# Four graph layers on one core: leaky ReLU split between ScalarE and TensorE, a third score tile sent by DMA transposes, copies and norms moved between engines

## The chip, the cores and the metric

One core of a Trainium2 chip runs the kernel. The metric is the device time of one execution in microseconds. Engines in the profile: PE (TensorE, matmuls), PEld (its weight loads), DVE (VectorE), ACT (ScalarE), POOL (GpSimd) and SP (SyncE, which here only issues DMAs).

## What is computed

The reference is a chain of four graph layers on `x` (16 graphs, 512 nodes, 64 features) with one adjacency matrix `adj` (512 x 512), each followed by a residual sum and a layer norm over the features:

```python
x = layernorm(x + L0(x))   # twice: relu(adj @ z @ W)
x = layernorm(x + L1(x))   # graph attention, 8 heads and an output head
x = layernorm(x + L2(x))   # sum of adj powers times weights, + bias
x = layernorm(x + L3(x))   # x @ W_self + adj @ x @ W_nb + bias

def gat_layer(x, graph, W, b):
    h = x @ W
    s = einsum('bnd,bmd->bnm', h, h) * graph
    s = where(s == 0.0, NEG_INF, s)
    a = softmax(s, axis=2)
    return einsum('bnm,bmd->bnd', a, h) + b
heads = vmap(lambda W, b: gat_layer(flow_x, graph, W, b))(Wh, bh)
x = leaky_relu(concat of the heads, negative_slope=0.01)
out = leaky_relu(gat_layer(x, graph, W_out, b_out), negative_slope=0.01)
```

The attention layer holds most of the time: 16 graphs x 8 heads of 512 x 512 scores, then 16 graphs of 512 x 512 scores for the output head.

## The kernel before, in words

**Units and tiles.** The attention runs over 72 units. A unit is a pair `e = 0, 1` of score matrices: 64 units for the heads (eight heads of a graph are four units, `u % 4`), and 8 for the output layer (two graphs each). A unit has `NB = 4` tiles, `l = 4 u + i`, of 128 rows x 512 columns for each of the two matrices. The two matrices lie in the two halves of TensorE's rows or columns (`tile_position`).

**Stages of a tile.** `scores` (PE, L1234 and L1244): the mask and three fp16 products into two PSUM banks. `scale_max` (DVE, L945): scores times adjacency from PSUM into a ring `E` of 8 tiles, with the maximum. `negate` (POOL, L480). `exps` (ACT, L640) with the row sum. `recip` (DVE, L956). `norm` (POOL, L486), two instructions. Then the tile must be turned (transposed) for the product with the values. Tiles 0 and 2 (`SENT`) are split into a high and a low fp16 half and turned by DMA (`send`, SP, L324, two transposes a tile): tile 0 by `high_0` (ACT, L649) and `low_0` (DVE, L925), tile 2 by `halves_2` (POOL, L496 and L499). Tiles 1 and 3 are turned by TensorE (`turn`, L1261, fp32) and copied from PSUM by `probs_low` (ACT, L657) and `probs_high` (DVE, L964).

**Stages of a unit.** `left` (PE, L1201 to L1203) makes the left side of the scores, `left_high` (ACT, L633) and `left_low` (DVE, L918) take it out. `times_values` (PE): an fp32 product for the turned tiles (L1279) and three fp16 products for the sent ones (L1288) into one PSUM bank. `u_high` (ACT, L662), `u_low` (DVE, L969). `head_out` (PE, L1300): times the head's weights. `cat_small` (ACT, L669) writes slope x (h + b) and `cat` (DVE, L976) takes max(h + b, that), which is the leaky ReLU; `add_h2` (PE, L1310) multiplies by the output layer's weights and sums over the heads of a graph; `keep_high` and `keep_low` take the sum out. Once a graph, POOL makes the values: `double` (L466 the fp16 high part, L468 the low part) and `values` (L474, an fp32 copy), and SP turns them (L315).

**What sets the order.** Each engine runs a list written out at build time. `slot` and `attention` put each operation of tile or unit at slot `first + LAG[name]`: the whole part is how many slots it lags, the fraction its place in the slot; the engines keep in step by semaphores alone. So a `LAG` changes an order on an engine, never the clock, and an instruction that waits holds up all that stand behind it on its engine. `wait_at_ends` waits only where the number is known at build time (here it always is).

**Around the attention.** Before it, layer 0: `turn_pair` (L1107), products `product` (L1112) and `a_rows` (L1143, one call is 12 matmuls of 512 columns), copies on ACT and DVE, and a layer norm in pieces (half `c`, block `i`): `ln_sum`, `ln_square`, `ln_var`, `ln_root`, `ln_inverse`, `ln_center`, `ln_scale`; which pieces are scaled on DVE and which on POOL is in `FAST`. The norm's pieces of the second half of layer 0 run inside units 1 to 4 (`later_*`), those of the attention's first half inside output units 4 and 5 (`early_*`). Behind the attention come layers 2 and 3 in the same manner. The loads of `x` are eight of 256 KB on SP, with the adjacency between them and the weights behind (L291 to L306).

## Time and profile before

| | |
|---|---|
| median of 3 runs | 1169.26 us (1168.3 to 1172.66) |
| profiled execution | 1165.15 us, its span 1163.4 us |
| mean granted TensorE clock | 0.98 |
| PE busy | 1019.5 us (88%), 10216 matmuls |
| DVE busy | 943.8 us (81%) |
| POOL busy | 860.8 us (74%) |
| ACT busy | 824.9 us (71%) |
| DMA transposes | 320 |

A busy share is a mean over stages with different limits. A matmul's end is modelled, so a busy PE is not PE at its peak. The gaps between two instructions of an engine aren't counted as busy. In a row of groups the columns are line, engine, operation, output<-input (partitions x elements, type), count, then busy us and mean ns of one, then the idle time before them and who ended it. In a timeline row they are start, duration, engine, line, operation, and in brackets the idle time before it and who ended it.

### The profile page before, as it was taken

How to read it: one execution, taken by the hardware profiler on the slowest of the kernel's cores; microseconds unless marked ns; L12 is line 12 of the kernel's file. 1: busy time of each engine (PE TensorE's matmuls, PEld its weight loads, DVE VectorE, ACT ScalarE, POOL GpSimd, SP SyncE). 2: the span in 40 equal slices, each digit the busy share in tenths (PEclk: the TensorE clock that was granted, in tenths of full speed). 3: DMA queues.
4: the chain of work that ended last, by engine and by line, in shares of the span. 5: the costliest groups of instructions: out<-in, count | busy, mean ns of one | idle time of the engine just before them, and what ended most of it. 6: DMA issues, size and time to landing. Idle time of an engine off the chain costs nothing.

```text
span 1163.4 us, 29101 instructions
## 1 busy us (share of the span) xinstructions
PE 1019.5 (88%) x10216; PEld 562.6 (48%) x10216; DVE 943.8 (81%) x2275; ACT 824.9 (71%) x1848; POOL 860.8 (74%) x1271
## 2 busy tenths in 40 slices
PE   6986888999999899899999999999899988579986
PEld 5542444445445444444444445454454555366544
DVE  3458988988889898898988989898899878767665
ACT  4346898888878787788887888788788777622322
POOL 3035878888888988889888888888888889921241
PEclk9998999999999999999999999999999999989998
DMA  6001344444443434434434434434434343200012
GB/s 149 1 10 44 76 78 87 96 88 95 89 92 83 101 87 92 97 83 93 100 83 101 92 83 95 95 82 96 101 75 101 83 74 74 64 10 1 1 28 46
DMA packets 343697, 88.02 MB, mean 76 GB/s; under 512 B 342016, under 2 KB 343040, under 8 KB 343552
## 3 DMA queue, kind: packets, MB, share of 16 engines
q1 hardware_dynamic: 343552, 86.16, 34.8%
q8 instruction: 82, 1.34, 0.5%
q14 instruction: 63, 0.52, 0.2%
HBM read 4.33 MB, written 2.10 MB: 6 GB/s over the span
## 4 chain that ended last, share of the span: by engine, by line
PE 34%; DVE 22%; POOL 20%; issue 11%; ACT 11%; SPq 1%; DVEq 0%; DMA 0%; ACTq 0%; POOLq 0%
POOL arena L486 11%; PE PS L1143 7%; ACT arena L640 7%; DVE arena L945 6%; DVE arena L976 5%; PE PS L1279 5%; PE PS L1244 4%; PE PS L1310 4%; POOL arena L499 4%; PE PS L1112 4%; PE PS L1261 3%; PE PS L1288 3%; PE PS L1234 3%; POOL negm L480 2%; POOL arena L496 2%
## 5 line engine op out<-in xcount | busy, mean ns | idle before, releaser
L640 ACT ACTIVATE arena<-arena,negm 128x512 f32<-128x512 f32 x576 | 409.2, 713 | 154.5 <-POOL negm L480 152.1
L486 POOL TENSOR_SCALAR arena<-arena,rinv 128x512 f32<-128x512 f32 x576 | 426.9, 741 | 82.8 <-DVE rinv L956 41.0
L945 DVE CUSTOM_DVE_ANT_0 arena<-PS,ADJX 128x512 f32<-128x512 f32 x576 | 372.2, 684 | 1.2 <-issue 0.6
L1244 PE MATMUL PS<-arena 64*128 64x512 f16 x1728 | 237.9, 381 | 0.0
L1234 PE MATMUL PS<-MASK,IM 64*128 64x512 bf16 x1152 | 175.1, 382 | 34.7 <-DVE mx L945 33.2
L499 POOL TENSOR_TENSOR arena<-arena 128x512 f16<-128x512 f32 x144 | 165.0, 1166 | 5.8
L1279 PE MATMUL PS<-arena 128*64 128x256 f32 x1152 | 141.9, 388 | 11.3 <-DVE arena L932 6.3
L1244 PEld LDWEIGHTS PS<-arena 64*128 64x128 f16 x1728 | 86.5, 95 | 103.5 <-issue 4.5
L480 POOL TENSOR_TENSOR negm<-zero,mx 128x2 f32<-128x2 f32 x288 | 98.4, 342 | 40.2 <-DVE mx L945 19.2
L1261 PEld LDWEIGHTS PS<-ident,arena 64*128 64x128 f32 x2304 | 84.3, 140 | 87.7 <-issue 87.7
L1261 PE MATMUL PS<-ident,arena 64*128 64x64 f32 x2304 | 103.4, 230 | 15.7 <-POOL arena L486 15.6
L1279 PEld LDWEIGHTS PS<-arena 128*64 128x64 f32 x1152 | 79.4, 138 | 71.8 <-issue 42.9
L640 ACT ACTIVATION_READ_ACCUMULATOR arena<-arena,negm 128x1 f32 x576 | 109.1, 189 | 0.0
L1288 PE MATMUL PS<-arena 128*64 128x256 f16 x1728 | 106.9, 273 | 0.0
L1143 PE MATMUL PS<-arena,ATh 128*128 128x512 f16 x320 | 96.4, 383 | 9.9 <-DVE arena L757 9.9
L964 DVE COPY arena<-PS 128x512 f32<-128x512 f32 x144 | 98.7, 685 | 6.4 <-PE PS L1261 6.0
L1288 PEld LDWEIGHTS PS<-arena 128*64 128x64 f16 x1728 | 96.1, 110 | 11.9 <-issue 0.4
L925 DVE TENSOR_TENSOR arena<-arena 128x1024 f16<-128x1024 f32 x72 | 96.6, 1342 | 0.8 <-ACT arena L649 0.8
L976 DVE SCALAR_TENSOR_TENSOR arena<-PS,bhP,arena 128x512 f32<-128x512 f32 x128 | 90.2, 746 | 3.0 <-ACT arena L669 1.1
L657 ACT ACTIVATE arena<-PS 128x512 f32<-128x512 f32 x144 | 84.2, 584 | 7.9 <-PE PS L1261 5.7
L1234 PEld LDWEIGHTS PS<-MASK,IM 64*128 64x128 bf16 x1152 | 45.7, 96 | 88.2 <-DVE mx L945 67.1
L956 DVE RECIPROCAL rinv<-rsum 128x2 f32<-128x2 f32 x288 | 46.7, 162 | 51.1 <-PE PS L1244 39.0
(136 smaller groups left out, 1467.7 us busy)
## 6 DMA issues: line engine op xcount, KB each, us to landing
arena<-arena SPq DMA_TRANSPOSE x320, 2.8
X<-in_x_dram SPq DMA_DIRECT2D x8, 256.0 KB, 4.9
out_dram<-X SPq DMA_DIRECT2D x8, 256.0 KB, 2.6
arena<-in_adj_dram SPq DMA_DIRECT2D x1, 1024.0 KB, 8.3
arena<-in_L_gnn_Wh_dram SPq DMA_DIRECT2D x2, 256.0 KB, 3.4
arena<-in_L_gnn_W_out_dram SPq DMA_DIRECT2D x1, 256.0 KB, 3.5
arena<-in_L_gnn_weight_dram SPq DMA_DIRECT2D x2, 80.0 KB, 3.0
arena<-in_L_gnn_net_params_dram SPq DMA_DIRECT2D x2, 32.0 KB, 2.4
```

What stands on the lines that cost most here:

```text
L480: pool.tensor_tensor(negm[:, r, :], zero[:, :], mx[:, r, :], ALU.subtract).then_inc(S["s_neg"], 1)
L486: last = pool.tensor_scalar(E[:, r, e, :], E[:, r, e, :], rinv[:, r, e:e + 1], P_SCALE, ALU.mult, ALU.mult)
L499: last = pool.tensor_tensor(P16[:, u % 2, 1, 1, e, :], E[:, r, e, :], P16[:, u % 2, 1, 0, e, :], ALU.subtract)
L640: last = act.activation(E[:, r, e, :], E[:, r, e, :], ACT.Exp, bias=negm[:, r, e:e + 1], accum_out=rsum[:, r, e:e + 1])
L945: dve.tensor_tensor_reduce(out=E[:, r, e, :], in0=scores_of(l)[e], in1=ADJX[:, l % NB, :], scale=1.0, scalar=-3.0e38, op0=ALU.mult, op1=AL ...
L976: dve.scalar_tensor_tensor(C32[:, u % 2, e, :], product_of(u)[e], bhP[:, h:h + 1], CS[:, e, :], ALU.add, ALU.max).then_inc(S["c_sb"], 1)
L1143: last = pe.matmul(of_bank(m), left[:, j, P * i:P * i + P], right[:, q, j, halfc(c)], start=(k == 0), stop=(k == 3 * NB - 1))
L1234: pe.matmul(bS[e], IM[r, F - F * h:F - F * h + P], MASK[r, i, h, :], start=(h == 0), stop=False, tile_position=(F * e, 0))
L1244: last = pe.matmul(bS[e], left_part[r, u % 2, block], right, start=False, stop=(way == 2), tile_position=(F * e, 0))
L1261: last = pe.transpose(turned(h)[:, j, e, :], E[rows, r, e, P * j:P * j + P], ident[rows, rows], tile_position=(F * h, 0))
L1279: pe.matmul(columns[HALF_ROWS[e], 1], v, PT[:, u % 2, e, j], start=(j == 0), stop=(j == NB - 1), tile_position=(0, F * e))
L1288: last = pe.matmul(columns[HALF_ROWS[e], 0], v, PT16[:, u % 2, part_p, e, j], start=(j == 0 and way == 0), stop=(j == NB - 1 and way == 2) ...
```

## The change

It does the following.

- **Leaky ReLU.** `cat` (DVE) and the scratch `CS` are gone. `rectify` (ACT) writes (1 - slope) x max(h + b, 0) with the scale in the activation, two instructions a unit as `cat_small` had. The slope's part, slope x (h + b), is linear, so it is added inside `add_h2`: six fp16 matmuls of 256 columns from U with mixed weights `MH`, `ML` = slope x W_head x W_out, and once a graph two one-row matmuls with the mixed bias `BR`. The mixed weights are made in front of the attention by 16 small matmuls, three ACT and three DVE instructions.
- **Third sent tile.** `SENT = (0, 1, 2)`: tile 1 is also split by ACT and DVE and sent by DMA; only tile 3 is turned by TensorE. `P16` has five slots in place of four; six transposes a unit for four. `halves_2` now waits for the product of the unit before (it waited for the one before that).
- **Left side.** `left` uses both halves of the array's rows, 256 columns each, into halves of the two banks that `turn` writes, and so waits for the copies out of them; the product's bank is free for the product alone.
- **Values of a graph.** The high half of XD is cast by ACT (`double_high`), the copy XF is gone (the product reads X), the low half stays on POOL. `negate` is a tensor_scalar by -1.
- **Norms.** The `later_*` pieces run at units 2, 5, 8, 11 (sums, centring, squares, variances) and 14, 16, 18, 20 (inverse, scale) with one square root for all four; the `early_*` ones end one unit later, with one root.
- **Layer 0.** Its last two `a_rows` run in slots 0 and 4 of the attention (`late_rows`), into banks of their own.
- **Loads.** `x` comes in 16 loads of one graph each on SP, and the first transposes wait for two of them; the adjacency and the weights are issued by ACT, in front of its first copy.
- **Order.** All `LAG` values are new; several `wait_at_ends` became `wait`.

```diff
-    "left": 1.85, "scores": 4.05, "turn": 8.0, "times_values": 12.35, "add_h2": 14.8,
-    "head_out": 13.3, "rows": 11.0,
-    "later_square": 1.4, "later_root": 12.45, "early_square": 17.35, "early_root": 18.45, "high_0": 8.25, "left_high": 2.45, "exps": 5.5, "probs_low": 7.8, "u_high": 12.55,
-    "cat_small": 13.65, "keep_high": 15.45, "rows_sb": 11.1,
-    "later_sum": 1.25, "later_var": 2.75, "later_inverse": 15.7, "early_sum": 15.5, "early_var": 18.2, "early_inverse": 18.45, "low_0": 9.4, "rows_low": 12.05, "left_low": 3.05, "recip": 7.05, "scale_max": 5.3, "probs_high": 8.9, "u_low": 13.5,
-    "cat": 14.55, "keep_low": 16.45, "take_out": 14.35, "leaky": 18.0,
-    "columns": 7.25, "send": 16.45,
-    "later_center": 17.7, "later_scale": 10.35, "early_center": 15.6, "early_scale": 19.2, "halves_2": 7.7, "double": 0.05, "values": 2.45, "negate": 5.55, "norm": 7.45, "add_x": 18.85,
+    "late_rows": 0.05, "left": 0.75, "scores": 3.4, "turn": 7.35, "times_values": 11.85, "add_h2": 13.55,
+    "head_out": 13.0, "rows": 9.4,
+    "later_square": 10.15, "later_root": 9.1, "early_square": 17.15, "early_root": 17.55, "double_high": 0.25, "late_relu": 0.7, "high_part": 8.35, "left_high": 1.5, "exps": 5.7, "probs_low": 8.55, "u_high": 13.1,
+    "rectify": 13.6, "keep_high": 14.7, "rows_sb": 10.4,
+    "later_sum": 5.0, "later_var": 12.15, "later_inverse": 19.2, "early_sum": 17.0, "early_var": 17.9, "early_inverse": 18.8, "low_part": 9.55, "rows_low": 11.75, "left_low": 2.65, "recip": 7.5, "scale_max": 5.55, "probs_high": 9.35, "u_low": 13.8,
+    "keep_low": 16.75, "take_out": 15.3, "leaky": 17.1,
+    "columns": 3.6, "send": 12.35,
+    "later_center": 12.55, "later_scale": 11.6, "early_center": 17.6, "early_scale": 21.9, "halves_2": 8.1, "double_low": 1.8, "negate": 6.05, "norm": 8.0, "add_x": 20.15,
...
-SENT = (0, 2)
+SENT = (0, 1, 2)
+SLOTS = 5
+LATER = (2, 5, 8, 11)
+LATER_ENDS = (14, 16, 18, 20)
...
+            for b in range(B):
+                sp.dma_start(X[:, :, F * b:F * b + F], x[b].rearrange("(i p) f -> p i f", p=P))\
+                    .then_inc(S[X_LOADED[b // 2]], 16)
...
-                    pool.tensor_copy(XD[:, g, 0], both).then_inc(S["xdh"], 1)
-                pool.tensor_copy(XF[:, u // 4 % 2], of_graph(at, u)).then_inc(S["xf"], 1)
-                pool.tensor_tensor(negm[:, r, :], zero[:, :], mx[:, r, :], ALU.subtract).then_inc(S["s_neg"], 1)
+                pool.tensor_scalar(negm[:, r, :], mx[:, r, :], -1.0, None, ALU.mult).then_inc(S["s_neg"], 1)
...
+                    act.activation(XD[:, g, 0], twice_graph(b), ACT.Copy).then_inc(S["xdh"], 1)
...
-                if i == SENT[0]:
+                if i in SENT[:2]:
                     wait(act, "av_ps", at.ubase + u - 1)
                     wait(act, "s_norm", at.base + l + 1)
-                    act.activation(P16[:, u % 2, 0, 0], E[:, l % RING], ACT.Copy).then_inc(S["b0_hi"], 1)
+                    act.activation(sent(at, u, i)[:, 0], E[:, l % RING], ACT.Copy).then_inc(S["b_hi"], 1)
...
-                    act.activation(CS[:, e, :], product_of(u)[e], ACT.Identity, bias=bhS[:, h:h + 1], scale=SLOPE)\
-                        .then_inc(S["c_small"], 1)
+                    act.activation(C32[:, u % 2, e, :], product_of(u)[e], ACT.Relu, bias=bhP[:, h:h + 1],
+                                   scale=(1.0 - SLOPE) * M_SCALE).then_inc(S["c_sb"], 1)
...
-                    dve.tensor_tensor(P16[:, u % 2, 0, 1], E[:, l % RING], P16[:, u % 2, 0, 0], ALU.subtract)\
-                        .then_inc(S["b0_lo"], 1)
+                    dve.tensor_tensor(parts[:, 1], E[:, l % RING], parts[:, 0], ALU.subtract).then_inc(S["b_lo"], 1)
...
+                for way in range(3):
+                    for e in (0, 1):
+                        m = slice(N // 2 * e, N // 2 * e + N // 2)
+                        last = pe.matmul(bH[HALF_ROWS[e], m], (ML if way == 1 else MH)[:, p, :],
+                                         (UL if way == 2 else UH)[:, u % 2, m], start=False, stop=(p == 3 and way == 2),
+                                         tile_position=(0, F * e))
```

## Rows read from the trace of the kernel before

**Rows 1.** Stretches by engine: us, busy (instructions), clock, DMA share, GB/s.

```profile
104.70:203.30 98.60, 81.16 (x854) 42.99 (x856) 86.34 (x222) 81.92 (x173) 79.03 (x112) 0.95 0.43 81
203.30:885.20 681.90, 632.23 (x6875) 325.90 (x6873) 600.76 (x1500) 555.74 (x1280) 601.65 (x865) 0.99 0.42 92
885.20:1014.10 128.90, 106.04 (x1227) 62.51 (x1223) 103.29 (x256) 95.59 (x217) 113.16 (x155) 0.99 0.37 75
```

**Rows 2.** Timeline of one unit, POOL, then VectorE.

```profile
560.65 2.50 POOL L486 TENSOR_SCALAR arena<-arena,rinv 128x512 f32<-128x512 f32 x2
...
570.77 1.46 POOL L486 TENSOR_SCALAR arena<-arena,rinv 128x512 f32<-128x512 f32 x2 [0.37 <-DVE rinv L956]
...
574.45 1.04 POOL L480 TENSOR_TENSOR negm<-zero,mx 128x2 f32<-128x2 f32 x1
...
561.43 1.24 DVE L925 TENSOR_TENSOR arena<-arena 128x1024 f16<-128x1024 f32 x1
```

**Rows 3.** What POOL waited for, 203 to 885 us: total, times, longest.

```profile
POOL arena L486 <- DVE rinv L956: 25.1, 57, 1.4
```

**Rows 4.** Groups by line, 400 to 640 us: busy, mean ns, idle before.

```profile
L640 ACT ACTIVATE arena<-arena,negm 128x512 f32<-128x512 f32 x156 | 110.7, 712 | 40.0 <-POOL negm L480 40.0
L486 POOL TENSOR_SCALAR arena<-arena,rinv 128x512 f32<-128x512 f32 x154 | 110.7, 719 | 19.1 <-DVE rinv L956 8.0
...
L1279 PE MATMUL PS<-arena 128*64 128x256 f32 x314 | 38.2, 385 | 0.0
L1288 PE MATMUL PS<-arena 128*64 128x256 f16 x480 | 29.6, 273 | 0.0
...
L480 POOL TENSOR_TENSOR negm<-zero,mx 128x2 f32<-128x2 f32 x78 | 28.8, 369 | 5.9
L1261 PE MATMUL PS<-ident,arena 64*128 64x64 f32 x624 | 27.7, 228 | 0.0
L925 DVE TENSOR_TENSOR arena<-arena 128x1024 f16<-128x1024 f32 x20 | 27.0, 1352 | 0.0
...
L649 ACT ACTIVATE arena<-arena 128x1024 f16<-128x1024 f32 x20 | 20.9, 1044 | 0.0
...
L969 DVE TENSOR_TENSOR arena<-PS,arena 128x512 f16<-128x512 f32 x20 | 13.8, 691 | 16.5 <-ACT arena L662 16.0
```

**Rows 5.** Two POOL lines over the whole span: ns min/median/max.

```profile
L486 POOL TENSOR_SCALAR arena<-arena,rinv x576: 691/692/1775, 95.8 to 1018.7; 128x512 f32<-128x512 f32 x192
...
L480 POOL TENSOR_TENSOR negm<-zero,mx x288: 193/195/1225, 92.9 to 1011.1; 128x2 f32<-128x2 f32 x144
```

**Rows 6.** The two copies of a graph on POOL, whole span.

```profile
L466 POOL CAST arena<-X x16: 605/609/611, 80.1 to 831.0; 128x512 f16<-128x512 f32 x16
...
L474 POOL COPY arena<-X x16: 392/396/397, 81.9 to 842.3; 128x256 f32<-128x256 f32 x16
```

**Rows 7.** Transposes on SP, 240 to 840 us; the page's time to landing.

```profile
L324 SPq DMA_TRANSPOSE arena<-arena x194: 1231/1232/1729, 239.9 to 838.4; - x194
...
arena<-arena SPq DMA_TRANSPOSE x320, 2.8
```

**Rows 8.** Timeline of POOL in the first unit.

```profile
99.82 1.77 POOL L486 TENSOR_SCALAR arena<-arena,rinv 128x512 f32<-128x512 f32 x2
```

**Rows 9.** Timeline of POOL at the end of the output layer.

```profile
1001.91 0.20 POOL L436 TENSOR_TENSOR arena<-arena 128x8 f32<-128x8 f32 x1
...
1005.17 1.47 POOL L444 TENSOR_TENSOR X<-arena 128x512 f32<-128x512 f32 x1
```

**Rows 10.** Timeline of the start: SP, ScalarE, TensorE, SP.

```profile
5.31 1.22 SPq L295 DMA_DIRECT2D arena<-in_adj_dram  x1
...
10.58 0.60 ACT L549 ACTIVATE arena<-PS 128x512 f32<-128x512 f32 x1 [8.58 <-PE PS L1107]
...
17.85 0.52 PE L1107 MATMUL PS<-ident,X 128*128 128x128 f32 x3 [0.35 <-DMA X<-in_x_dram]
...
19.93 0.62 SPq L303 DMA_DIRECT2D arena<-in_L_gnn_W_out_dram  x1
```

More of the change, by code:

```diff
@@ L75 @@
 BLOCKS_LANDED = ("b_even", "b_odd")
-SENT = (0, 2)
+SENT = (0, 1, 2)
+SLOTS = 5
+X_LOADED = ["ld_x%d" % p for p in range(PAIRS)]
+LATER = (2, 5, 8, 11)
+LATER_ENDS = (14, 16, 18, 20)
 UNIT_STEPS = NB * UNITS
@@ L208, in __init__ @@
                 self.base = STEPS * it if self.heads else STEPS * (B // 2)
-                self.half = STEPS // 2 * it if self.heads else STEPS // 2 * (B // 2)
                 self.twice = 2 * STEPS * it if self.heads else 2 * STEPS * (B // 2)
@@ L1181, in _ @@
             a_rows(1, 0, 3)
-            p_half(1, 1)
-            for i in range(NB):
-                a_rows(1, 1, i)
+            pe.wait_ge(S["ld_b"], LD_B)
+            pe.wait_ge(S["wo"], 1)
+            pe.wait_ge(S["g_lo"], 2)
+            for h in range(H):
+                last = pe.matmul(PS[0:1, 7, 0:F], bhT[:, h:h + 1], WO[:, h, :], start=(h == 0), stop=(h == H - 1))
+            last.then_inc(S["mix_ps"], 1)
+            p_half(1, 1)
+            for h in range(H):
+                last = pe.matmul(PS[:, 6, F * h:F * h + F], WT[:, h, :], WO[:, h, :], start=True, stop=True)
+            last.then_inc(S["mix_ps"], 1)
+            a_rows(1, 1, 0)
+            a_rows(1, 1, 1)
             pe.wait_ge(S["bd_ready"], 10)
-            pe.wait_ge(S["g_lo"], 2)
-            pe.wait_ge(S["wo"], 1)
+            pe.wait_ge(S["mix_lo"], 3)
             pe.wait_ge(S["wd"], 4)
@@ L1191, in _, with late_rows @@
             pe.wait_ge(S["q_done"], 2 * PAIRS)
-            AV_AHEAD = before("times_values", "left")
-            assert before("rows", "left") == AV_AHEAD and LAG["rows"] < LAG["times_values"]
+            assert LAG["times_values"] - NB < LAG["rows"] < LAG["times_values"]
+            def late_rows(at, u):
+                if at.ubase + u < 2:
+                    a_rows(1, 1, 2 + u)
             def left(at, u):
                 g = u // 4 % 2
-                wait(pe, "u_lo", at.ubase + u - AV_AHEAD)
+                wait(pe, "p_low", at.ubase + turned_before(u))
+                wait(pe, "p_high", at.ubase + turned_before(u))
@@ L1206, in sum_h2 @@
+                last.then_inc(S["y_ps"], 1)
             def sum_h2(at, u):
-                wait(pe, "u_lo", at.ubase + u - AV_AHEAD)
+                wait(pe, "p_low", at.ubase + turned_before(u))
+                wait(pe, "p_high", at.ubase + turned_before(u))
                 wait(pe, "h2_sb", 2 * u + 2)
-                for e in (0, 1):
-                    unit = IE[:, F - F * e:F - F * e + P]
-                    pe.matmul(bU, unit, H2h[:, 2 * u + e, :], start=(e == 0), stop=False)
-                    last = pe.matmul(bU, unit, H2l[:, 2 * u + e, :], start=False, stop=(e == 1))
+                for half in (0, 1):
+                    m = slice(N // 2 * half, N // 2 * half + N // 2)
+                    for e in (0, 1):
+                        unit = IE[:, F - F * e:F - F * e + P]
+                        pe.matmul(halves_of_left[:, half, :], unit, H2h[:, 2 * u + e, m], start=(e == 0), stop=False)
+                        last = pe.matmul(halves_of_left[:, half, :], unit, H2l[:, 2 * u + e, m], start=False, stop=(e == 1))
@@ L1250, in turn @@
                     return
-                k = at.half + l // 2
+                k = at.ubase + l // NB
                 r = l % RING
+                wait(pe, "y_lo", capped(at.ubase + lefts_before(l), UNITS))
                 wait(pe, "p_low", k)
@@ L1307, in add_h2 @@
                     wait(pe, "h2_sb", at.graph(u))
+                if at.ubase + u == 0:
+                    wait(pe, "am_ev", LATE[0] + 1)
                 wait(pe, "c_sb", at.ctwice + 2 * u + 2)
                 for e in (0, 1):
[L1310 to L1311 removed]
+                    pe.matmul(bH[HALF_ROWS[e]], WO[:, 2 * p + e, :], C32[:, u % 2, e, :], start=(p == 0), stop=False,
+                              tile_position=(0, F * e))
+                if p == 0:
+                    for k in (0, 1):
+                        pe.matmul(bH[HALF_ROWS[0]], BR[0:1, k, :], ones[0:1, :], start=False, stop=False,
+                                  tile_position=(0, 0))
+                for way in range(3):
+                    for e in (0, 1):
+                        m = slice(N // 2 * e, N // 2 * e + N // 2)
+                        last = pe.matmul(bH[HALF_ROWS[e], m], (ML if way == 1 else MH)[:, p, :],
+                                         (UL if way == 2 else UH)[:, u % 2, m], start=False, stop=(p == 3 and way == 2),
+                                         tile_position=(0, F * e))
                 last.then_inc(S["h2_ps"], 1)
             def rows(at, u):
[L1315 removed]
+                wait(pe, "u_lo", at.ubase + u)
                 for e in (0, 1):
```

340 lines of the change are left out of this document (178 added, 162 removed).

## The prediction

> **What bounds the kernel now.** I read the profile in this order: busy shares, the span cut into stretches, the groups of one calm stretch, who waited on GpSimd (POOL), and last the timeline of one unit. A unit is two heads of one graph (four tiles of scores); 64 units of heads are followed by 8 of the output layer.
>
> The stretches show that nearly all the time is one steady run. From the third-tile cast of unit 7 to that of unit 62, 55 units take 681.9 us, 12.40 us each; the seven units before take 98.6 us (14.1 each) and the nine behind 128.9 us (14.3 each) [rows 1]. In the steady stretch no engine stands out by busy time: TensorE 632, POOL 602, VectorE 601, ScalarE 556 of 682 us [rows 1]. Busy time alone does not decide, because POOL loses some 0.07 to 0.10 us between any two instructions, which isn't counted (the pair of norms at 570.77 takes 1.46 us for two of 0.69) [rows 2, 5]. So I ask instead how long POOL really waited: in the whole steady stretch 25.1 us, on VectorE's reciprocal, 57 times, under 4% of it [rows 3]. ScalarE waited 40.0 us in 240 us for POOL's negation, 17% [rows 4]. TensorE is second: busy for 93% by records whose ends are modelled. POOL is therefore the first bound, TensorE and VectorE are close behind, and ScalarE has room.
>
> **What holds POOL up.** In the timeline the VectorE subtraction that makes the low half of a sent tile (line 925, both inputs and the output in SBUF) stops POOL. A pair of norms takes 2.50 us beside it where 1.46 is usual, 1.04 more; a negation of 0.195 us takes 1.04, 0.85 more [rows 2, 5]. The means of the calm stretch, which has 20 such subtractions, say the same: the 78 negations cost 0.369 against 0.195 us (13.6 us more), the 154 norms 0.719 against 0.692 (4.2 more), together 17.8 us, 0.89 us for each subtraction [rows 4, 5]. VectorE's other large operations of a unit (line 945, line 976), which have an input in PSUM, lie beside norms of the usual length. The Trainium skill, page "SBUF — State Buffer", in its reading of the port diagram, calls the port pair of VectorE and GpSimd an exclusive lock, which a VectorE instruction with two SBUF inputs holds to its end; by that rule each subtraction would cost POOL its whole length, 1.35 us, and the sum below would be some 29 us more. The row has only 0.85 to 1.04, and I go by the row.
>
> **The change, part by part, against the profiled execution.** That run took 1165.15 us, its span 1163.4; the median of the runs shown is 1169.26, 4.1 more, so 4.1 is added at the end.
>
> 1. A second tile of each unit is sent by DMA. Per unit VectorE gets one more 128x1024 subtraction of the kind above. If POOL has no slack, that is 0.89 us a unit: 55 x 0.89 = +49 us in the steady stretch. Bounds: 0 if it always fell in a wait of POOL's, 1.04 if it always met a norm. I take 0.89, since POOL's waits are few.
> 2. POOL loses the two copies per graph (the cast into XD and the copy into XF): 0.61 + 0.40 + two gaps of 0.08 = 1.17 us [rows 6]. The 55 units hold some 14 graphs: -16 us. The low half of XD stays. Its negation becomes a one-input operation on two columns; nothing in the trace shows that form, the nearest POOL rows (0.19 us) let me take 0, ends -0.05 and +0.05 us each, at most 12 us either way over 220 of them.
> 3. POOL's waits shrink, as everybody else is less loaded. Of 25.1 us some 20 are above a usual gap. I take 13 of them gone (-13), ends 0 and -20.
>    Steady stretch: 49 - 16 - 13 = **+20 us**, 12.76 us a unit.
> 4. TensorE: half of the fp32 transposes go (27.7 us in 19.5 units, so -0.7 a unit), half of the fp32 product's columns (38.2, so -1.0), the fp16 product grows by half (29.6, so +0.8); the projection uses both halves of the array (-0.3), six new fp16 matmuls of 256 columns for the slope's part cost a quarter of what line 1288 costs (+0.4) [rows 4]. Two matmuls of one row per graph add 0.1. Together -0.8 us a unit. Costed at nothing for the end: POOL is the cover. If POOL were not the bound, the gain would be up to 0.8 x 64 = 51 us.
> 5. VectorE: two leaky steps and one copy from PSUM, 128x512 each, go; one subtraction of 1.35 comes [rows 4]. It is relieved a little; nothing on the path. But a subtraction that meets the two long POOL subtractions of a sent tile may itself be held up by one of them.
> 6. ScalarE: one more 128x1024 cast (1.04 us) a unit and one cast a graph of half that width, one PSUM copy less [rows 4]. The positive part replaces the leaky step's small half, same size and source, so 0. Some +0.6 us a unit, hidden in the 2 us a unit that ScalarE waits for POOL. The new thing is the order: behind the wait for TensorE's head product stand both positive parts, and only then the exponentials. If the cover goes, up to 0.6 x 64 = 38 us.
> 7. SP: six transposes a unit for four. One takes 1.23 us of SP, and lands 2.8 us after issue [rows 7]; with the graph's two, 6.5 x 1.23 = 8.0 of 12.8 us, still free. The DMA share goes from 0.42 to some 0.6 [rows 1]. The send now stands behind a wait for the product of the unit before the last; what is queued behind it is only the next send. POOL's third tile now waits for the previous unit's product, which lies some 2 slots back: 0, and what is behind that wait is every negation and norm, so a late product would be paid in full.
> 8. The first units. The norm of the second half of the graphs loaded units 1 to 4 with its sums, centrings and scalings on VectorE and a root (with its table loads) on ScalarE. Spread over units 2 to 20 with one root, these units should run at POOL's pace: 7 x 12.76 = 89.3 us, plus a stop of POOL for each of 12 VectorE operations with two SBUF inputs (a pair of norms took 1.77 for 1.46 us beside one, so 0.31 each, +4 [rows 2, 8]): 93 for 98.6, **-5 us**; ends -12 and 0.
> 9. The output layer and the drain: 9 x 0.89 = +8, for POOL has no wait at all there. The two newton chains and scalings that POOL did between the last norms, from 1001.91 to 1006.64, move behind them: -4.7 [rows 9]. **+3 us**; ends -4 and +8.
> 10. The start: the first transposes wait for two loads of one graph each in place of four loads of eight graphs, and ScalarE's first copy of them starts at 10.58 us now; the second half's transposes waited 0.35 us for their loads at 17.85, so the bytes are nearly the limit [rows 10]. Ten issues (the matrix and the weights) move to ScalarE's queue, ahead of its first copy, which had 8.58 us of idle time before it [rows 10]. The price of an issue there is not in the trace; on SP the adjacency's took 1.22 and the last weight's 0.62 us, so ten take some 6.8 us and fit into that idle time [rows 10]. The mixed weights add 16 small matmuls and a chain ScalarE-VectorE of some 2 us in front of the attention, against which one block of 2.6 us is put off into it. **-3 us**; ends -5 and +3.
>
> Sum: 20 - 5 + 3 - 3 = +15. 1165.15 + 15 + 4.1 = **1185 us** (rounded), 1.3% slower. With the ends: the low one 49 - 16 - 20 = +13, -12, -4, -5, so -8: 1161; the high one 33, 0, 8, 3, so +44: 1213.
>
> **The rivals.**
> A, faster: the added subtraction costs POOL little. For it: POOL's 25.1 us of waits come just before norms, after the reciprocal, and VectorE's subtraction moves in the order, so it could fall there; the relief of TensorE and VectorE is real. Against it: both fixed places in the timeline hit POOL, and POOL has hardly any wait to give. If each costs 0.45 us: 25 - 16 - 20 = -11, first units -12, drain -1, start -3: -27, **1142 us**. It decides below 0.65 us each: the sum without the added stops is +15 - 63 = -48 us (the stops: 71 x 0.89 = 63), and 48 / 71 is 0.68.
> B, no change: the stops cost what I say, but POOL's waits vanish wholly and start, first units and drain give near their ends: 13 - 9 - 2 - 4 = -2, **1167 us**.
> C, much slower: ScalarE's order makes the next bound. It waits for the product, the head product waits for VectorE's low half of U, and the exponentials stand behind the positive parts; the norm on POOL then waits for its reciprocal. VectorE already waited 16.0 us in 19.5 units on ScalarE there [rows 4], and one scores step less now lies between the product and the head product, so an added 0.4 us (a POOL wait of today, 0.37 [rows 2]) each unit is plausible: 0.4 x 71 = +28, **1213 us**. Against it: ScalarE has 2 us a unit free. That sent tiles land late would look the same from outside and is part of this case.
> That the change would not do what it says I give nothing: the operations are counted from the code.
>
> **How the numbers follow.** Mine 0.45, A 0.24, B 0.16, C 0.15. About 0.5% (5.8 us, to 1163.4 and 1175.1) can be told from no change. Faster: A, and a quarter of B: 0.28. Same: most of the rest of B and a little of mine: 0.13. Slower: 0.59. The likeliest case alone spans 1173 to 1198. The range takes in B and C up to 1210, and A's upper part down to 1148; outside are the better half of A and the worse part of C, 2 in 10. A count of the unknown operations' bounds (1161 to 1213) lies within it but for 3 us.
>
> **What would show it.** Right: POOL busy over 90% of the steady stretch with waits under 3%; a steady unit of 12.6 to 12.9 us; negations and norms with a stretched one for every line-925 kind subtraction, twice a unit; TensorE's busy share down to some 83%; ScalarE's idle time still on POOL's negation. A: stretched POOL operations without longer units, and POOL waiting less than 1%. C: POOL's wait for the reciprocal over 5%, behind ScalarE's positive parts or late landings. Wrong outright: a steady unit below 12.2 us, which means that POOL was not the bound or that the stops are not paid; or the start or drain moving by over 10 us.

## The result and the profile after

The changed kernel takes 1234.94 us (median of 4 runs, 1226.7 to 1238.51) against 1168.78 us (1167.66 to 1172.66) for the kernel before beside it: ratio 1.0552, interval 1.0528 to 1.0577. The forecast was 1185 us. The direction was right; the loss of 66 us is more than four times the +15 us of the sum. The profiled execution took 1238.51 us, its span 1236.7.

The same stretches as in [rows 1], cut at the third-tile cast of units 0, 7, 62 and 71 (now line 510). Columns: stretch, its us, busy us of PE, PEld, DVE, ACT, POOL, granted clock, DMA share, GB/s.

```profile
112.70:213.50 100.80, 79.28 (x814) 42.02 (x814) 80.58 (x193) 76.20 (x166) 83.48 (x108) 0.93 0.64 117
213.50:957.90 744.40, 616.98 (x6504) 322.68 (x6506) 598.94 (x1418) 596.81 (x1295) 647.04 (x839) 0.98 0.70 122
957.90:1088.60 130.70, 105.58 (x1150) 63.53 (x1146) 109.78 (x249) 98.68 (x215) 115.96 (x144) 0.93 0.62 111
```

The 55 steady units cost 62.5 us more (13.53 us each for 12.40), the start 8.0, the first seven units 2.2, the output units 1.8; the rest is 1.2 shorter: 73.3 in all, between the spans of the two profiled executions (66 between the medians). TensorE is busy for 83% of the steady stretch, as forecast. POOL is busy for 87%, not over 90.

One unit of the changed kernel and the start of the next, POOL and VectorE. Columns: start, duration, engine, line, operation, and in brackets the idle time before it.

```profile
562.38 1.50 DVE L975 TENSOR_TENSOR arena<-arena 128x1024 f16<-128x1024 f32 x1
562.89 1.06 POOL L493 TENSOR_SCALAR negm<-mx 128x2 f32<-128x2 f32 x1
565.02 2.28 POOL L513 TENSOR_TENSOR arena<-arena 128x512 f16<-128x512 f32 x2
566.55 1.83 DVE L975 TENSOR_TENSOR arena<-arena 128x1024 f16<-128x1024 f32 x1
567.40 2.31 POOL L499 TENSOR_SCALAR arena<-arena,rinv 128x512 f32<-128x512 f32 x2
...
572.15 1.46 POOL L499 TENSOR_SCALAR arena<-arena,rinv 128x512 f32<-128x512 f32 x2 [0.30 <-DVE rinv L1005]
...
579.15 3.26 POOL L513 TENSOR_TENSOR arena<-arena 128x512 f16<-128x512 f32 x2
579.93 1.46 DVE L975 TENSOR_TENSOR arena<-arena 128x1024 f16<-128x1024 f32 x1
```

There are two VectorE subtractions (L975) a unit, and each meets a POOL instruction that takes 0.84 to 0.98 us more than its like: the negation 1.06 us for 0.22, the pair of norms 2.31 for 1.46, and, new, the pair of half subtractions of tile 2 (L513) 3.26 where the pair at 565.02 takes 2.28. The same in the groups of the calm stretch, 400 to 640 us (busy us, mean ns, idle before), and over the whole span (ns min/median/max):

```profile
L499 POOL TENSOR_SCALAR arena<-arena,rinv 128x512 f32<-128x512 f32 x144 | 108.4, 753 | 17.7 <-DVE rinv L1005 7.9
L975 DVE TENSOR_TENSOR arena<-arena 128x1024 f16<-128x1024 f32 x36 | 54.1, 1502 | 0.0
L513 POOL TENSOR_TENSOR arena<-arena 128x512 f16<-128x512 f32 x36 | 53.3, 1502 | 1.5
L493 POOL TENSOR_SCALAR negm<-mx 128x2 f32<-128x2 f32 x71 | 26.4, 371 | 6.2 <-DVE mx L994 0.3
```

```profile
L493 POOL TENSOR_SCALAR negm<-mx x288: 215/219/1086, 100.0 to 1082.6; 128x2 f32<-128x2 f32 x144
L513 POOL TENSOR_TENSOR arena<-arena x144: 1145/1158/2223, 113.9 to 1091.7; 128x512 f16<-128x512 f32 x144
L975 DVE TENSOR_TENSOR arena<-arena x144: 1204/1499/2178, 111.1 to 1088.8; 128x1024 f16<-128x1024 f32 x144
```

Against the usual lengths, POOL's norms are 8.8 us long in 18 units ((753 - 692) x 144), the negations 10.8 and the half subtractions 12.4: 1.78 us a unit. VectorE pays too: its subtraction has a median of 1499 ns here, 1280 before.

What waited for what, 204 to 930 us (us in all, times, longest), to be read beside [rows 3]:

```profile
PE PS L1319 <- POOL arena L499: 66.3, 51, 2.5
POOL arena L499 <- DVE rinv L1005: 30.6, 72, 1.8
PE PS L1347 <- DMA arena<-arena: 21.6, 18, 2.4
PE PS L1256 <- DMA arena<-arena: 8.5, 9, 1.4
POOL arena L510 <- PE PS L1347: 8.5, 6, 1.8
```

TensorE now stands 66 us in front of `turn` (L1319), waiting for POOL's norm; 22 us before the product (L1347) and 8.5 us before the left side (L1256) it waits for DMA transposes. (In the kernel before, no wait of TensorE's came to more than 19 us in the steady stretch.) SP's page row answers to [rows 7]:

```profile
arena<-arena SPq DMA_TRANSPOSE x464, 3.2
```

I counted every POOL instruction of the steady stretch in both traces, the part of it above its line's usual length, gaps up to 0.1 us, and idle time beyond that. Per unit, before and after: own work 10.15 and 10.00, stretching 0.91 and 1.84, gaps 0.97 and 1.05, waits 0.37 and 0.64; sums 12.40 and 13.53. POOL's waits are 4.7% of the unit; the prediction's sign of being right was under 3%.

The longest of TensorE's waits are paid a second time, by its clock. A wait of 2.40 us for transposes, and what the product behind it takes; then the same product in another unit; then the stretch from 305.50 with all engines (PE, PEld, DVE, ACT, POOL, clock, DMA share, GB/s):

```profile
304.99 3.51 PE L1347 MATMUL PS<-arena 128*64 128x384 f16 x24 [2.40 <-DMA arena<-arena]
...
575.06 2.14 PE L1347 MATMUL PS<-arena 128*64 128x384 f16 x24 [1.20 <-DMA arena<-arena]
...
305.50:309.00 3.50, 3.50 (x26) 1.69 (x22) 0.00 (x0) 0.40 (x1) 1.58 (x4) 0.51 0.85 161
```

For 3.5 us the granted clock is at the lower level, 1.2 GHz. The steady stretch holds eight such episodes, five behind a wait of 2.0 to 2.4 us for the norm and three behind one as long for transposes; the kernel before has two, each behind a wait of 1.57 us. The nine units with low clock are 14 us longer in all than full-clock units of the same place in their graph, the two of the kernel before 3 us: some 11 of the 62.5 us lie there, the waits themselves included.

The start of the changed kernel; the last rows answer to the copies of [rows 6]:

```profile
9.63 1.09 PE L1147 MATMUL PS<-ident,X 128*128 128x128 f32 x4 [9.63 <-DMA X<-in_x_dram]
...
13.01 1.11 PE L1147 MATMUL PS<-ident,X 128*128 128x128 f32 x4 [2.29 <-DMA X<-in_x_dram]
...
16.89 1.09 PE L1147 MATMUL PS<-ident,X 128*128 128x128 f32 x4 [1.07 <-DMA X<-in_x_dram]
```

```profile
89.97 0.61 ACT L666 ACTIVATE arena<-X 128x512 f16<-128x512 f32 x1
...
90.66 1.15 POOL L487 TENSOR_TENSOR arena<-X,arena 128x512 f16<-128x512 f32 x1 [4.35 <-ACT arena L666]
91.31 1.01 PE L1182 MATMUL PS<-arena,ATh 128*128 128x512 f16 x2 [3.03 <-issue]
```

TensorE waits twice more for the loads of x, 3.4 us, and the first graph's values, which POOL began at 80.12 before, begin at 89.97. Nine more traces of this kernel with later edits have the same 16 loads: their layer 0's last products begin at 79.7 to 82.7 us, this one's at 82.94. With the old loads (eight traces) they begin at 76.3 to 77.3.

### The profile page after: what moved, and what is told of

Its sections match the earlier page's. It is cut to its first block, busy times and chain, and to the rows that moved or that the text cites. A ratio compares the mean times of both kernels' runs of the same rounds, so it can differ in the third digit from the quotient of the medians.

```text
span 1236.7 us, 27932 instructions
## 1 busy us (share of the span) xinstructions
PE 1005.1 (81%) x9736; PEld 562.2 (45%) x9736; DVE 938.6 (76%) x2150; ACT 862.0 (70%) x1852; POOL 916.0 (74%) x1239
## 4 chain that ended last, share of the span: by engine, by line
POOL 33%; PE 24%; DVE 13%; issue 9%; ACT 8%; DMA 7%; SPq 5%; DVEq 0%; POOLq 0%; ACTq 0%
POOL arena L499 14%; POOL arena L513 11%; PE PS L1182 7%; DMA arena<-arena 6%; PE PS L1347 4%; ACT arena L678 4%; SPq L336 4%; PE PS L1152 4%; POOL arena L510 4%; POOL negm L493 4%; DVE arena L994 4%; DVE arena L975 3%; PE PS L1301 3%; PE PS L1319 2%; PE PS L1291 2%
## 5 line engine op out<-in xcount | busy, mean ns | idle before, releaser
L975 DVE TENSOR_TENSOR arena<-arena 128x1024 f16<-128x1024 f32 x144 | 219.5, 1524 | 0.1
L513 POOL TENSOR_TENSOR arena<-arena 128x512 f16<-128x512 f32 x144 | 213.3, 1502 | 6.2
L1347 PE MATMUL PS<-arena 128*64 128x384 f16 x1728 | 158.1, 334 | 23.7 <-DMA arena<-arena 23.7
L687 ACT ACTIVATE arena<-arena 128x1024 f16<-128x1024 f32 x144 | 150.6, 1046 | 0.0
L1319 PE MATMUL PS<-ident,arena 64*128 64x64 f32 x1152 | 55.1, 238 | 101.2 <-POOL arena L499 100.9
L493 POOL TENSOR_SCALAR negm<-mx 128x2 f32<-128x2 f32 x288 | 109.3, 380 | 36.3 <-DVE mx L994 12.4
L1347 PEld LDWEIGHTS PS<-arena 128*64 128x64 f16 x1728 | 99.8, 112 | 65.4 <-DMA arena<-arena 29.5
L1319 PEld LDWEIGHTS PS<-ident,arena 64*128 64x128 f32 x1152 | 46.7, 148 | 118.0 <-issue 118.0
L707 ACT ACTIVATE arena<-PS,bhP 128x512 f32<-128x512 f32 x128 | 80.9, 683 | 22.9 <-PE PS L1359 22.3
L1013 DVE COPY arena<-PS 128x512 f32<-128x512 f32 x72 | 49.8, 691 | 51.9 <-PE PS L1319 51.0
L510 POOL CAST arena<-arena 128x1024 f16<-128x1024 f32 x72 | 74.4, 1034 | 11.2 <-PE PS L1347 11.0
L1018 DVE TENSOR_TENSOR arena<-PS,arena 128x512 f16<-128x512 f32 x64 | 44.2, 691 | 42.4 <-ACT arena L700 41.0
```

The lines of the kernel that those rows point to most:

```text
L493: pool.tensor_scalar(negm[:, r, :], mx[:, r, :], -1.0, None, ALU.mult).then_inc(S["s_neg"], 1)
L513: last = pool.tensor_tensor(parts[:, 1, e, :], E[:, r, e, :], parts[:, 0, e, :], ALU.subtract)
L687: act.activation(sent(at, u, i)[:, 0], E[:, l % RING], ACT.Copy).then_inc(S["b_hi"], 1)
L975: dve.tensor_tensor(parts[:, 1], E[:, l % RING], parts[:, 0], ALU.subtract).then_inc(S["b_lo"], 1)
L1319: last = pe.transpose(turned(h)[:, j, e, :], E[rows, r, e, P * j:P * j + P], ident[rows, rows], tile_position=(F * h, 0))
L1347: last = pe.matmul(sent_columns[HALF_ROWS[e]], v, PT16[:, u % 2, part_p, e, j], start=(j == 0 and way == 0), stop=(j == NB - 1 and way == ...
```

## The experiments

Ratios are to the kernel before, run beside each, with 95% intervals. "Steady" is us per unit between the casts of unit 7 and 62. Edits are cut to their core.

**The added subtraction (point 1).** Two kernels change what VectorE does for tile 1 from unit 5 on, nothing else: `a_nosub1` copies two columns in place of the subtraction, `a_redsub1` sums over the tile. Both leave tile 1's low half of the probabilities out.

```diff
+                    if i == 1 and at.ubase + u >= 5:
+                        dve.tensor_copy(parts[:, 1, :, 0:1], parts[:, 0, :, 0:1]).then_inc(S["b_lo"], 1)
+                        return
```
```diff
+                        dve.reduce_sum(scr[:, :], E[:, l % RING], AX).then_inc(S["b_lo"], 1)
```

> From unit 5 on the low half of tile 1 is not subtracted (a two-column copy stands for it), so the sent low half is stale; DMAs unchanged. Stops theory: 67 subtractions of 0.93 us of stopped GpSimd go, and SP is no longer held behind the late low half: -60 to -75 us, about 1165 us. Rival (late transposes, or ScalarE's order, make the steady unit long): under -30 us.

> From unit 5 on the subtraction of tile 1's low half is replaced by a VectorE sum over the same 128x1024 tile, with one input, about 1.1 us: VectorE's time stays, the second SBUF input goes. Stops theory: nearly as fast as without the subtraction, within 15 us of it, GpSimd's stretched operations down to about 0.9 us a unit. Rival (VectorE's own time or the position of the operation counts, not the stop): within 15 us of the changed kernel.

Without it 1169.14 us, ratio 1.0018 (0.9999 to 1.0037); with a one-input sum over the same tile 1182.72 us, 1.0136 (1.0103 to 1.0169). The steady stretch of the second:

```profile
211.20:907.70 696.50, 613.00 (x6510) 309.42 (x6512) 572.97 (x1417) 598.24 (x1298) 596.71 (x840) 0.99 0.77 131
```

```profile
L977 DVE TENSOR_REDUCE scr<-arena x67: 1201/1215/1220, 185.8 to 1031.8; 128x2 f32<-128x1024 f32 x67
```

Both are as the stops theory had them. POOL's stretching is 0.9 us a unit in both, as before the change, and 1.84 with the subtraction. The sum keeps VectorE for 1.215 us and stops nobody. So the exchange costs 1234.94 - 1182.72 = 52 us for 67 subtractions, 0.78 us each (point 1 had 0.89); the stretching alone, 0.93 x 67, would be 62. VectorE's time costs another 14 us, which I had put at nothing.

The waits do not go with the stops. The steady stretch of `a_nosub1` (207.4 to 893.9 us), then that of `a_redsub1` (us in all, times, longest):

```profile
DVE rinv L1008 <- ACT arena L678: 75.0, 48, 3.4
POOL arena L499 <- DVE rinv L1008: 30.3, 84, 1.6
PE PS L1322 <- POOL arena L499: 20.2, 25, 1.6
```

```profile
POOL arena L500 <- DVE rinv L1009: 39.0, 87, 2.0
```

TensorE's wait for the norm falls from 65 to 20 us without the stop, and one episode of low clock is left, three with the sum. But POOL's wait for the reciprocal stays at 30 us, and is 39 with the sum. By the count from above POOL waits 0.51 us a unit in `a_nosub1` and 0.68 in `a_redsub1`, against 0.64 in the changed kernel and 0.37 before. The two kernels differ by 0.17 us a unit in these waits, 9 us: that is where VectorE's time is paid. The reciprocal itself now waits 75 us for ScalarE's exponentials (0.6 us in the kernel before).

**The third sent tile's transposes (points 7 and C).** Tile 1's two transposes are left out from unit 2 on (the product's wait counts two transposes a unit less).

```diff
-                if i in SENT:
+                if i in SENT and (i != 1 or at.ubase + u < 2):
```

> From unit 2 on tile 1 is split but its two transposes are not issued (the product reads a stale turned tile). DMA theory: TensorE's waits for landings (48 us over the steady stretch) go, and with them the 0.27 us a unit that GpSimd waits more than before: -15 to -30 us, about 1212 us. If only the stops count: under -5 us.

1226.91 us, 1.0509 (1.0476 to 1.0541): 8 us of the 66 between the medians, 5 by the ratios, whose intervals overlap. Both theories missed (-15 to -30 us, and under -5). Late landings cost little, if anything that these runs can tell.

**The order (C, and what the waits showed).** `a_turn` puts TensorE's turn behind the scores of its slot, `a_rect` ScalarE's positive parts behind the exponentials, `a_turn_rect` does both.

```diff
-    "turn": 7.35
+    "turn": 7.45
-    "rectify": 13.6
+    "rectify": 13.75
```

> The changed kernel with TensorE's turn of tile 3 behind the scores of its slot (7.45 for 7.35), since TensorE waited 66 us in it for GpSimd's norm with the scores queued behind. If this order makes GpSimd's extra wait (0.27 us a unit): -10 to -20 us. If the stops alone make the unit: within 5 us of the changed kernel.

> The changed kernel with ScalarE's two positive parts behind the exponentials of their slot (13.75 for 13.6). Case C of the prediction (the exponentials stand behind the positive parts and the reciprocal comes late): -10 to -20 us. Stops theory: within 5 us of the changed kernel.

> The changed kernel with both order edits: TensorE's turn behind the scores of its slot, and the positive parts behind the exponentials. If the two waits are separate links the gains add: 1219 - 6 = about 1213 us, ratio to before 1.040. If both uncover the same wait: 1219, ratio 1.046. Either way the stops of POOL stay (1.84 us a unit), so it can't come near 1170.

`a_turn`: 1219.07 us, 1.0465 (1.044 to 1.0491), steady 13.20; `a_rect`: 1229.06, 1.055 (1.0535 to 1.0566), steady 13.41; both: 1225.99, 1.0514 (1.0496 to 1.0532), steady 13.36. The turn's place costs 16 us between the medians, 10 by the ratios; the positive parts' place 6, or nothing by the ratios. With the turn moved, moving the positive parts too makes it 7 us slower, which neither theory had. The waits of `a_turn`, 204 to 930 us:

```profile
PE PS L1347 <- DMA arena<-arena: 19.1, 19, 2.1
PE PS L1319 <- POOL arena L499: 18.1, 32, 1.3
...
PE PS L1256 <- DMA arena<-arena: 13.4, 10, 2.3
POOL arena L499 <- DVE rinv L1005: 12.4, 25, 1.7
```

TensorE's wait for the norm falls from 66.3 to 18.1 us, and POOL's for the reciprocal from 30.6 to 12.4: the scores that stood behind the waiting turn come earlier, and with them the next exponentials and reciprocals. POOL's waits are 0.29 us a unit. Two episodes of low clock are left of eight: 13 of the 18.5 us that the steady stretch gained in this trace are in the units with such episodes.

Is the turn's place bad by itself? The same edit without tile 1's subtraction:

> The changed kernel without the subtraction of tile 1's low half from unit 5 on (that part of the probabilities is left out), and with TensorE's turn behind the scores. If the turn's place costs by itself, it gains here as it did in the changed kernel: 1169 - 16 = about 1153 us, ratio 0.987. If the turn's place only hurts because the stopped POOL makes its norms late, nothing is left to gain: 1165 to 1170, ratio 1.00.

1168.11 us, 1.0017 (1.0002 to 1.0032), the same as without the edit, with one episode of low clock in both. So the order costs only where the subtraction is there: it is worth 1234.94 - 1169.14 = 66 us with the turn ahead of the scores, and 1219.07 - 1168.11 = 51 behind them. The second is less than the 62 us that POOL is stretched, as POOL's waits then fall from 0.53 to 0.29 us a unit. That the stop and not VectorE's time makes the order matter is likely, as TensorE's wait for the norm is 18 us with the sum, but the sum was not run with the turn moved.

**The loads (point 10).** `a_oldloads` gives the changed kernel the loads of before: eight of x and all others on SP, and the first transposes wait for four.

> The changed kernel with the loads and their order of before (x in eight loads on SP, adjacency and weights on SP behind them). The two traces put the start 8.0 us later (first third-tile cast at 112.7 against 104.7 us). Theory: the adjacency and the weights, now in flight beside x, delay the x loads, and that is all of it: some 8 us less than the changed kernel, about 1227 us. Rival: the mixed weights in front of the attention hold up the start; then 2 us or less come back.

1234.92 us, 1.057 (1.0523 to 1.0616): no gain in the medians, though in the trace unit 0's cast comes at 107.9 for 112.7 and the span is 1230.4. The runs of both kernels spread over 11 us, so 5 us are not told apart. (The spread goes with the granted clock: the changed kernel's fastest run had 0.972 over the whole execution, the others 0.964 to 0.966.) What stands are the traces: layer 0's last products began at 77.29 with the old loads and at 82.94 with the new, and no trace with the new loads has them as early as any with the old.

**The copies and norms alone (points 2 and 8).** In the kernel before: the high half of XD by ScalarE, XF gone. The first try moved SP's graph transposes too, as the change does:

```diff
-    "columns": 7.25, "double": 0.05
+    "columns": 3.6, "double": 1.05, "double_high": 0.25
-                    pool.tensor_copy(XD[:, g, 0], both).then_inc(S["xdh"], 1)
+                    act.activation(XD[:, g, 0], both, ACT.Copy).then_inc(S["xdh"], 1)
-                    wait(pe, "xf", at.graph(u) + 1)
```

> The kernel before with one part of the change: the high half of XD is cast by ScalarE, the fp32 copy XF is gone (the product reads X). Theory (GpSimd is the bound of before, point 2 of the sum): 1.17 us a graph come back, -16 to -18 us, about 1150 us. Rival (another loop of waits sets the pace, so that GpSimd's relief turns into GpSimd's waits): under -6 us.

> The kernel before with the copies moved as in b_copies and the norms inside the attention spread as in the change (sums at units 2, 5, 8, 11, inverses at 14 to 20, one root a half; the early ones end a unit later). Theory (points 8 and 9): another -5 to -12 us against b_copies. Rival (the norms' VectorE operations stop GpSimd wherever they stand): within 3 us of b_copies.

1340.51 us (1.1495, 1.1467 to 1.1523) and, with the norms spread, 1350.31 (1.1588, 1.1571 to 1.1606). This is no test of the copies: with `send` left in its old place, a graph's transposes stood ahead of finished sends on SP, waiting for values not yet made.

```profile
PE PS L1296 <- DMA arena<-arena: 136.4, 13, 10.9
```

(What TensorE waited for, 204 to 1000 us: us in all, times, longest.) The product waited up to 11 us once a graph. With "columns" back at 7.25 and "double" at 0.6:

> The kernel before with only the copies of a graph moved: XD's high half is cast by ScalarE, the copy XF is gone and the product reads X; the graph's two transposes stay in SP's old place, behind the sends, which the earlier try with these copies had changed too. Theory (POOL is the bound, term 2): 16 graphs x 1.17 us less on POOL, 1148 to 1155 us, ratio 0.983 to 0.990, the graph's unit about 1 us shorter than 13.3. Rival 1 (only half arrives, as in the changed kernel, where the negation and the gaps ate the rest): about 1160. Rival 2 (ScalarE's cast ahead of exponentials costs what POOL gains): 1165 or more.

> As the run before it, with the change's spreading of the norms added: the second half's norm at units 2, 5, 8, 11 and 14 to 20 with one root, the attention's first half's one with one root. Theory (term 8): the first seven units shorten by 5 us and nothing else moves, so 5 us below the run before it. Rival (in the changed kernel the first seven units did not shorten: the VectorE steps with two SBUF inputs at units 2 to 20 stop POOL and the steady stretch pays): no difference, or up to 4 us more.

1182.76 us (1.0144, 1.0117 to 1.0171) and 1192.58 (1.0219, 1.0195 to 1.0243): the first in the range of its second rival, the second beyond all that was expected. POOL's own work fell by 0.23 us a unit, as forecast, but its waits doubled (0.73 for 0.37) and the graph's unit grew from 13.3 to 14.2 us. Its timeline:

```profile
494.21 0.62 ACT L637 ACTIVATE arena<-X 128x512 f16<-128x512 f32 x1
494.91 3.40 SPq L315 DMA_TRANSPOSE arena<-arena  x2
495.00 2.09 POOL L467 TENSOR_TENSOR arena<-X,arena 128x512 f16<-128x512 f32 x1 [1.24 <-ACT arena L637]
499.58 0.09 PEld L1210 LDWEIGHTS PS<-arena,GH 64*128 64x128 f16 x1 [1.58 <-issue]
499.61 0.37 PE L1210 MATMUL PS<-arena,GH 64*128 64x512 f16 x1 [1.11 <-DMA arena<-arena]
```

POOL waits for ScalarE's cast, and TensorE's left side for the transposes, 2.5 us behind the low half. In the kernel before the low half was ready 6.36 us ahead of it. (POOL's low half takes 2.09 us for 1.16 here because it now meets VectorE's subtraction; POOL's stretching in all stays at 0.92 us a unit.) So I made each graph's high half two slots earlier, the low half 0.8 of a slot earlier, and left the first graph's on POOL:

```diff
-                if u % 4 == 0:
+                u += 1
+                if u % 4 == 0 and at.graph(u) < B:
-    "double_high": 0.25, "double": 0.6
+    "double_high": 2.25, "double_first": 0.05, "double": 3.8
```

> The kernel before with its copies moved as in the run before (high half on ScalarE, no XF), but each graph's copies made two slots ahead of where they stood for that unit, and the first graph's left on POOL. Theory: POOL's two copies are worth what term 2 said once the values are not late; the moved copies cost 17 us only because the graph's left side then stands waiting for the two transposes (1.1 us a graph and POOL behind it) and because the first cast stood behind layer 0's last copies on ScalarE (+6 us at the start). Then 1148 to 1155 us, ratio 0.985 to 0.991, the graph's unit 12.3 to 12.6 us, no wait of the left side on DMA. Rival: the cast costs ScalarE and the exponentials behind it that much wherever it stands: 1165 to 1175.

> As the run before it, with the change's spreading of the norms. Theory: with the late values gone, units 1 to 4 shorten by 5 us, but twelve VectorE steps with two SBUF inputs move among loaded units, as in the earlier try with the norms, which was 10 us slower than its partner: 0 to 5 us better than the run before it by term 8, 5 to 10 us worse if the norms' new place itself is at fault.

`b_early`: **1154.28 us, 0.9902 (0.9887 to 0.9917)**, 1% faster than the kernel before and the fastest here of the kernels that leave nothing out. Its steady stretch, 12.14 us a unit:

```profile
204.60:872.60 668.00, 630.02 (x6885) 329.89 (x6881) 605.83 (x1500) 563.44 (x1293) 589.40 (x840) 1.00 0.43 93
```

The graph's unit takes 12.6 us, and neither the left side nor POOL's low half waits. Stretching, gaps and waits are as in the kernel before (0.90, 0.97, 0.35), so point 2's copies are worth 14 us in 55 units (forecast 16), if the values are not late.

With the norms spread: 1161.06 us (0.9955, 0.9942 to 0.9969), 7 us worse. The stretches, for units 0 to 7, 7 to 20 and 20 to 62:

```profile
102.40:194.80 92.40, 80.87 (x862) 43.29 (x862) 81.98 (x204) 72.18 (x164) 76.24 (x108) 0.96 0.43 87
194.80:362.30 167.50, 151.38 (x1617) 78.47 (x1619) 148.79 (x373) 137.47 (x309) 140.78 (x200) 0.98 0.43 88
362.30:875.00 512.70, 481.21 (x5254) 251.63 (x5251) 466.75 (x1155) 430.91 (x988) 450.36 (x641) 1.00 0.42 93
```

Against `b_early` (97.6, 158.1 and 509.9 us) the first seven units gain 5.2 us, units 7 to 20 lose 9.4 and the next 42 lose 2.8. Of the 9.4 us, POOL's waits are 7.7 and its stretching 1.4, so the pieces cost by waits far more than by stops. The output units are 2.0 us shorter and what follows them 4.2 longer, so the later end of the attention's norm (point 9) gains nothing either. The pieces were not made cheaper by spreading; they were moved into units that have no room.

**The same cure in the changed kernel**, with the turn moved, and with and without tile 1's subtraction:

> The changed kernel with TensorE's turn behind the scores (the better order) and the graph's copies two slots ahead of the graph's unit, the first on POOL. Theory: each graph's unit of 14.2 us loses its 1.3 to 2 us wait for the transposes: 13 x 1.4 = 18 us, the start 3 to 5 us: 1219 - 22 = about 1197 us, ratio 1.027. The stops of POOL stay. Rival (the wait is covered by POOL's stops in these units): 1215 to 1219.

> The same without the subtraction of tile 1's low half from unit 5 on (that part of the probabilities is left out). If stops and late values are separate costs, 1168 - 22 = about 1146 us, ratio 0.983: what the change's other parts would be worth without the added stop. If not, above 1160.

With the subtraction 1219.25 us (1.0453, 1.042 to 1.0487), no better than `a_turn`, as its rival had it: the graph's unit falls from 14.2 to 13.7, others rise. Without it 1153.1 (0.9887, 0.9872 to 0.9903), 15 us better than its partner `a_nosub1_turn` (22 were expected), and POOL's waits fall from 0.53 to 0.35 us a unit. So the late values cost 15 us where POOL is stopped once a unit, and nothing that shows where it is stopped twice. What covers them there was not tested. And 1153 is no better than `b_early`: what else the change takes off TensorE and VectorE gives nothing that shows, as points 4 and 5 had it.

## Why the prediction was wrong

**The bound and the stop (1): right.** POOL bounds the time, and the added subtraction stretches it by 0.93 us a unit (forecast 0.89), 51 us in the 55 steady units. By exchange it costs 0.78 us each, over the 0.65 below which rival A begins: A falls, but some of the stop does fall in waits. The Trainium skill, page "SBUF — State Buffer", in its reading of the port diagram, says that whichever of VectorE's instruction with two SBUF inputs and GpSimd's starts first holds the pair to its end. The runs agree with both sides of it (a one-input sum of 1.215 us stops nobody; VectorE's subtraction itself grows to 1499 ns), but POOL loses 0.84 to 0.98 us at a time, not the whole instruction.

**The waits (3): the step that failed, 28 us off.** I took 13 us of POOL's waits as gone, "as everybody else is less loaded". They rose by 0.27 us a unit, 15 us. Less load says nothing of order, and the waits did not fall with the load: with the added subtraction left out, where it is least, they are 0.51 us a unit, with early values as well 0.35, against 0.37 before. They are lower only in `a_turn` (0.29) and `a_early` (0.30), where POOL's stops are still twice a unit. What the runs show in place of the term:

- Late values, once a graph: 0.18 us a unit, 15 us of time where tile 1's subtraction is left out.
- VectorE's time (5): a one-input sum of 1.2 us, added where the subtraction was left out, costs 14 us, by POOL's waits (0.17 us a unit more). I had put it at nothing.
- The turn's place: in the changed kernel it makes 0.35 us of the 0.64, and 10 to 16 us of the time. TensorE stands 66 us in front of the turn with the next scores behind it, so the reciprocals come later; the longest of these waits are followed by 3.5 us at 1.2 GHz. Without the subtraction the same order costs nothing.

These don't add up to the 0.27, as each was measured with others changed; how the rise splits in the changed kernel itself stays open. I had priced the stop on POOL alone, and had not asked who stands behind the norm on TensorE.

**The copies (2): right as a term, half delivered.** Own work of POOL fell by 8 us, not 16: the one-input negation takes 219 ns for 195, 4 x 55 x 0.024 = 5 us, within my ends, and the gaps rose by 4. The missing step is that a moved copy has a due time. Alone in the kernel before, with the cast at the change's slot, the move lost 17 us; two slots ahead (and the first graph's left on POOL) it gained 12.

**The first units (8): -5 forecast, +2.2 measured.** Alone, the spreading gave just 5 us there, as I had it; what I left out is that units 7 to 20 receive the pieces, 9 us. In the changed kernel the added stops (0.8 us in each of these units, 5.5 us) eat the gain; the forecast had them in its pace of 12.76 us a unit, but the units ran at 14.40. The 2 us that remain are not explained.

**The start (10): -3 forecast, +8.0 measured,** outside my ends. In the traces the loads account for some 5 to 6 us of it; the timed medians can't tell this. The first graph's cast stands on ScalarE behind layer 0's copies and the mixed weights: in the kernel before (which has no mixed weights) that place moved unit 0's third-tile cast from 104.7 to 110.8, with the loads unchanged, and with the first graph's copies back on POOL it came at 107.0. How much of that the late blocks of layer 0 hide in the changed kernel, no run shows.

**Output layer and drain (9): +3 forecast, +1.8 - 1.2 measured,** near by the sum alone: in the kernel before the later norm made the drain 4.2 us longer. **TensorE (4), ScalarE (6), SP (7):** the forecast had nothing on the path, and the transposes of tile 1 cost 8 us at most. **Rival C** had the size of the loss nearest (1213) and the right link, a late reciprocal in front of POOL's norm, but the wrong place: ScalarE's positive parts are 6 us at most, late landings 8.

In short: +58 us beyond the sum are waits 28, copies and negation 12, start 11, first units 7, the stop 2 and the output units and drain -2 (rounded). The added stop was sized right. The 28 us of waits are the failed step.

## What to carry over

A stop of the bounding engine has no price of its own: the same subtraction cost 66 us in one order of TensorE's queue and 51 in another. Read what stands behind each instruction that waits for the stopped engine, and look at TensorE's granted clock behind the longest waits. Don't take waits as gone because the other engines have less to do: name the instruction that will come earlier. When work is moved to an engine with room, find the consumer and its slack in the trace (here 6.36 us before, 2.5 us needed): the same move cost 17 us in one place and gained 12 in another. Work spread over more units is paid where it lands, so add up both stretches.

## What the hardware showed that I had not expected

- Behind TensorE's waits of 2.0 to 2.4 us the granted clock was 0.51 for some 3.5 us, and a product of 24 matmuls took 3.51 us for 2.14. Such an episode came eight times in the changed kernel's steady stretch, and twice with the turn behind the scores.
- The stop between VectorE and POOL works both ways: a VectorE subtraction of 1.2 us takes up to 2.18 us where POOL's half subtractions run, and one of these up to 2.22 us for 1.16.
- A wait on SP in front of two DMA transposes of a graph, ahead of finished sends, stopped TensorE's product for up to 11 us a graph and cost 15% of the kernel's time.
- With the DMA share at 0.70 for 0.42 in the steady stretch, a DMA transpose lands 3.2 us after issue for 2.8; and a tensor_scalar on two columns takes 219 ns on POOL where a two-input subtraction takes 195.
